# The residual sum as a DMA that adds x from DRAM to the gated tile, with a ring of eight gated tiles

## The edit

`add(i)` no longer runs an addition on GpSimd. GpSimd issues a DMA that reads the same tile of x from DRAM (the input in layer 0, the output tensor after it) and adds it to the gated tile in SBUF; SyncE then stores the gated tile. The ring of gated tiles has 8 places, not 2, with a semaphore for each place, and `gating` waits for the store of eight tiles before. The place of a loaded x is free once the tile is normalised, and a load in a later layer waits for the store of that tile in the layer before.

```diff
--- before.py
+++ after.py
@@ -25,6 +25,7 @@
 N_RING = 18
 NORM_RING = 12
 NORM_LEAD = 10
+GATED_RING = 8
 STAT_LEAD = 20
 LOAD_LEAD = 23
 PREP_FIRST = 16
@@ -59,7 +60,7 @@
         normed = sb("normed", [P, NORM_RING, ROWS], F32)
         n_hi = sb("n_hi", [P, N_RING, ROWS], F16)
         n_lo = sb("n_lo", [P, N_RING, ROWS], F16)
-        gated = sb("gated", [P, 2, ROWS], F32)
+        gated = sb("gated", [P, GATED_RING, ROWS], F32)
 
         stats = sb("stats", [P, 3, TURN], F32)
         stats_turned = sb("stats_turned", [P, 3, TURN], F32)
@@ -84,7 +85,7 @@
         gated_ready = sem("gated_ready")
         magnitudes = sem("magnitudes")
         kept = sem("kept")
-        summed = sem("summed")
+        summed = [sem(f"summed{r}") for r in range(GATED_RING)]
 
         stats_ready = sem("stats_ready")
         turned = sem("turned")
@@ -97,7 +98,7 @@
         hi_ready = sem("hi_ready")
         lo_ready = sem("lo_ready")
         x_loaded = [sem(f"x_loaded{r}") for r in range(X_RING)]
-        stored = [sem(f"stored{r}") for r in range(X_RING)]
+        stored = [sem(f"stored{r}") for r in range(GATED_RING)]
 
         w_loaded = [sem(f"w_loaded{j}") for j in range(tiles + 2)]
         w_summed = sem("w_summed")
@@ -142,13 +143,17 @@
                 layer, t = divmod(j, per_layer)
                 src = x_dram if layer == 0 else out_dram
                 if j >= X_RING:
-                    sp.wait_ge(stored[j % X_RING], 16 * (j // X_RING))
+                    sp.wait_ge(normed_ready, j - X_RING + 1)
+                if layer > 0:
+                    before = j - per_layer
+                    sp.wait_ge(stored[before % GATED_RING], 16 * (before // GATED_RING + 1))
                 sp.dma_start(xs[:, j % X_RING, :], src[t // tiles, t % tiles]).then_inc(x_loaded[j % X_RING], 16)
 
             def store_x(i):
                 t = i % per_layer
-                sp.wait_ge(summed, i + 1)
-                sp.dma_start(out_dram[t // tiles, t % tiles], xs[:, i % X_RING, :]).then_inc(stored[i % X_RING], 16)
+                r = i % GATED_RING
+                sp.wait_ge(summed[r], 16 * (i // GATED_RING + 1))
+                sp.dma_start(out_dram[t // tiles, t % tiles], gated[:, r, :]).then_inc(stored[r], 16)
 
             def load_w(q):
                 if q >= tiles + 2:
@@ -172,8 +177,8 @@
                 if LOAD_LEAD <= i + LOAD_LEAD < total:
                     load_x(i + LOAD_LEAD)
                 store_x(i)
-            for r in range(X_RING):
-                sp.wait_ge(stored[r], 16 * len(range(r, total, X_RING)))
+            for r in range(GATED_RING):
+                sp.wait_ge(stored[r], 16 * len(range(r, total, GATED_RING)))
 
         @block.tensor
         def _(pe):
@@ -226,7 +231,7 @@
 
             def magnitude(i):
                 act.wait_ge(gated_ready, i + 1)
-                nc.scalar.activation(banks[:, i % tiles, :], gated[:, i % 2, :], ACT.Abs).then_inc(magnitudes, 1)
+                nc.scalar.activation(banks[:, i % tiles, :], gated[:, i % GATED_RING, :], ACT.Abs).then_inc(magnitudes, 1)
 
             def normalise(j):
                 b = batch_of[j]
@@ -276,17 +281,17 @@
             def gating(i):
                 e = i % tiles
                 dve.wait_ge(gates, i + 1)
-                if i >= 2:
-                    dve.wait_ge(summed, i - 1)
-                nc.vector.tensor_tensor(gated[:, i % 2, :], normed[:, i % NORM_RING, :], banks[:, e, :],
+                if i >= GATED_RING:
+                    dve.wait_ge(stored[i % GATED_RING], 16 * (i // GATED_RING))
+                nc.vector.tensor_tensor(gated[:, i % GATED_RING, :], normed[:, i % NORM_RING, :], banks[:, e, :],
                                         ALU.mult).then_inc(gated_ready, 1)
 
             def keep(i):
                 layer, e = i // per_layer, i % tiles
                 dve.wait_ge(magnitudes, i + 1)
                 nc.vector.scalar_tensor_tensor(
-                    out=gated[:, i % 2, :], in0=banks[:, e, :], scalar=threshold[:, layer:layer + 1],
-                    in1=gated[:, i % 2, :], op0=ALU.is_ge, op1=ALU.mult).then_inc(kept, 1)
+                    out=gated[:, i % GATED_RING, :], in0=banks[:, e, :], scalar=threshold[:, layer:layer + 1],
+                    in1=gated[:, i % GATED_RING, :], op0=ALU.is_ge, op1=ALU.mult).then_inc(kept, 1)
 
             def statistics(j):
                 dve.wait_ge(x_loaded[j % X_RING], 16 * (j // X_RING + 1))
@@ -414,9 +419,11 @@
                 nc.gpsimd.tensor_scalar(shift, mean, std_inv, -1.0, ALU.mult, ALU.mult).then_inc(coef_ready, 1)
 
             def add(i):
+                layer, t = divmod(i, per_layer)
+                src = x_dram if layer == 0 else out_dram
+                r = i % GATED_RING
                 pool.wait_ge(kept, i + 1)
-                nc.gpsimd.tensor_tensor(xs[:, i % X_RING, :], xs[:, i % X_RING, :], gated[:, i % 2, :],
-                                        ALU.add).then_inc(summed, 1)
+                nc.gpsimd.dma_start(gated[:, r, :], src[t // tiles, t % tiles], accum_op=ALU.add).then_inc(summed[r], 16)
 
             def limit_piece(q):
                 layer, e = divmod(q, tiles)
```

## What the kernel has to compute

```python
def _conv_ref(coeffs, W, b, threshold):
    gate = jax.nn.sigmoid(jnp.einsum('bcnd,ed->bcne', coeffs, W) + b)
    gated = coeffs * gate
    return jnp.where(jnp.abs(gated) < threshold, 0.0, gated)

# _gn: mean and variance over groups of 32 channels and the 128 positions of a sample
for layer in range(4):
    x = x + _conv_ref(_gn(x), W[layer], b[layer], threshold[layer])
```

## The kernel as it stood

| what | value |
|---|---|
| time, median of 3 executions | 2791.91 us (2791.82 to 2795.43) |
| the profiled execution: its time, its span | 2793.44 us, 2791.6 us |
| TensorE busy (matmuls) | 2667.5 us, 96% of the span |
| ScalarE busy | 1764.9 us, 63% |
| VectorE busy | 1505.9 us, 54% |
| GpSimd busy | 965.3 us, 35% |
| DMA: data moved, share of 16 engines | 287.52 MB, 31.4% for loads and stores |

### Profiler output for the unedited kernel

One profiled execution on the slowest core, in us unless ns is written; L12 is line 12 of the kernel. 1 busy time (PEld: TensorE's weight loads), 2 busy tenths in 40 slices (PEclk: granted clock), 3 DMA queues, 4 the chain that ended last, 5 costly groups with the idle time before them and its releaser, 6 DMA issues.

```text
span 2791.6 us, 34919 instructions
## 1 busy us (share of the span) xinstructions
PE 2667.5 (96%) x12288; PEld 1204.4 (43%) x12288; DVE 1505.9 (54%) x2868; ACT 1764.9 (63%) x3650; POOL 965.3 (35%) x813
## 2 busy tenths in 40 slices
PE   0579999999999999999999999999999999999998
PEld 0234444444444444444444444444444444444444
DVE  1275555565554665555555555566555555555542
ACT  2176666666666676666666666666666666666663
POOL 1133333433333343333333333344333333333332
PEclk9889999999999999999999999999999999999999
DMA  4033333333332333333333333333333333333311
GB/s 151 1 106 110 109 106 99 113 114 113 106 99 98 113 121 114 113 107 111 101 103 109 110 109 106 99 110 117 113 106 99 106 99 106 99 104 100 104 63 53
DMA packets 152527, 287.52 MB, mean 103 GB/s; under 512 B 17184, under 2 KB 17184, under 8 KB 152352
## 3 DMA queue, kind: packets, MB, share of 16 engines
q1 hardware_dynamic: 152352, 285.30, 31.4%
HBM read 151.01 MB, written 134.22 MB: 102 GB/s over the span
## 4 chain that ended last, share of the span: by engine, by line
PE 93%; issue 4%; ACT 1%; POOL 1%; DVE 0%; DMA 0%; POOLq 0%; SPq 0%
PE banks L184 93%; ACT normed L238 1%; POOL w_hi L434 0%; ACT n_hi L247 0%; ACT w_hi L215 0%; ACT banks L223 0%; DMA w_hi<-w_t 0%; POOL w_max L425 0%; POOL coef_turned L412 0%; DVE stats L296 0%; POOL w_max L428 0%; ACT banks L229 0%; DVE n_lo L320 0%; POOL coef_turned L414 0%; DVE gated L287 0%
## 5 line engine op out<-in xcount | busy, mean ns | idle before, releaser
L184 PE MATMUL banks<-n_hi,w_hi 128*128 128x512 f16 x4096 | 1558.2, 380 | 116.8 <-DVE n_lo L320 78.4
L184 PE MATMUL banks<-n_lo,w_hi 128*128 128x512 f16 x4096 | 1557.8, 380 | 0.0
L184 PE MATMUL banks<-n_hi,w_lo 128*128 128x512 f16 x4096 | 1557.4, 380 | 0.0
L418 POOL TENSOR_TENSOR xs<-xs,gated 128x512 f32<-128x512 f32 x512 | 829.7, 1620 | 1361.2 <-DVE gated L287 1358.8
L238 ACT ACTIVATE normed<-xs,coef 128x128 f32<-128x128 f32 x2048 | 857.7, 496 | 226.6 <-DVE coef L314 226.6
L223 ACT ACTIVATE banks<-banks,bias,z_scale 128x512 f32<-128x512 f32 x512 | 381.9, 746 | 649.6 <-PE banks L184 649.6
L281 DVE TENSOR_TENSOR gated<-normed,banks 128x512 f32<-128x512 f32 x512 | 350.2, 684 | 603.5 <-ACT banks L223 603.4
L184 PEld LDWEIGHTS banks<-n_hi,w_hi 128*128 128x128 f16 x4096 | 401.6, 98 | 608.1 <-DVE n_lo L320 83.3
L184 PEld LDWEIGHTS banks<-n_hi,w_lo 128*128 128x128 f16 x4096 | 402.0, 98 | 487.0 <-issue 6.6
L184 PEld LDWEIGHTS banks<-n_lo,w_hi 128*128 128x128 f16 x4096 | 401.7, 98 | 484.2 <-issue 4.0
L287 DVE SCALAR_TENSOR_TENSOR gated<-banks,threshold,gated 128x512 f32<-128x512 f32 x512 | 380.0, 742 | 308.8 <-ACT banks L229 308.8
(11 more groups left out here) (26 smaller groups left out, 149.6 us busy)
## 6 DMA issues: line engine op xcount, KB each, us to landing
out_t<-xs SPq DMA_DIRECT2D x512, 256.0 KB, 2.0
xs<-out_t SPq DMA_DIRECT2D x384, 256.0 KB, 2.8
xs<-x_t SPq DMA_DIRECT2D x128, 256.0 KB, 2.9
landing<-w_t SPq DMA_DIRECT2D x24, 512.0 KB, 3.8
w_hi<-w_t SPq DMA_DIRECT2D x4, 512.0 KB, 7.3
w_lo<-w_t SPq DMA_DIRECT2D x4, 512.0 KB, 8.2
bias<-b_t SPq DMA_DIRECT2D x1, 16.0 KB, 7.1
threshold<-thr_t SPq DMA_DIRECT2D x1, 2.0 KB, 6.7
```

Source lines behind the costliest of these rows:

```text
L184: last = nc.tensor.matmul(banks[:, e, :], w[:, half, e, k * P:(k + 1) * P], n[:, j, :], start=(k == 0 and w is w_hi and n is n_hi), stop=( ...
L418: nc.gpsimd.tensor_tensor(xs[:, i % X_RING, :], xs[:, i % X_RING, :], gated[:, i % 2, :], ALU.add).then_inc(summed, 1)
```

## Expected

TensorE was taken to set the pace from about 176 us to the last product. The kernel before, 2791.9 us, plus some 3 us at the end gave 2795 us, 8 times in 10 between 2791 and 2799.

## On the chip

New time over old: 1.0015, so close to no change.

Over 20 runs of each, the changed kernel took 2798.34 us (median; 2795.09 to 2800.17) and the kernel before 2794.32 us (2791.82 to 2796.04): a ratio of 1.0015, 95% interval 1.0009 to 1.0022, or 4.0 us more. The profiled execution has a span of 2796.2 us against 2791.6 us, 4.6 us more.

A forecast was written before the change was run, and what follows sets the result against it.

The forecast's parts named there:

- The middle stays as it is, because TensorE sets the pace there.: Mid-kernel: TensorE busy for all 600 us, 5.18 us per tile; nothing the change touches feeds it directly, so no time change.
- An adding transfer costs about twice a plain one, and the DMA share rises to about 0.7.: DMA engines in mid-kernel: a plain transfer costs about 0.88 us, an adding one perhaps twice; share from 0.34 to about 0.7.
- The feared case: Mid-kernel: adding transfer costs five plain ones, 6.16 us per tile against 5.18, 3285 us in all; chance of slower 0.18.
- The deeper ring and the moved wait are off the path.: Gating product's wait, mid-kernel: moves from the sum two tiles back to the store eight back, 41 us for a few us.
- At the end an issue and a landing of 4 to 5 us replace 1.34 us, so the end comes 3 us later.: After the last threshold product: issue of 1 to 2 us plus landing of 2.8 us replace the addition's 1.34 us.
- Store and ending take 3.06 us, as before.: Kernel's end, after the last addition at 2788.54 us: store and ending take the remaining 3.06 us of the 2791.6.

## Looking back

### Why the prediction was right

The main cause of the 4.0 us is the end of the program, behind the last threshold product. That stretch grew from 4.40 to 8.31 us, by 3.9 us, while the 2595.18 us between the starts of the eleventh sigmoid and of the last one stayed the same to the hundredth. With the last two sums moved to VectorE and the other 510 left to the adding DMA, the stretch was 3.18 us and the kernel took 2791.59 us against 2793.77 us of the kernel before (ratio 0.9992, interval 0.9982 to 1.0001): the loss was gone. That the stretch was 1.2 us shorter than before the change comes half of VectorE's faster sum and half of the shorter waits of SyncE.

- *The middle stays as it is, because TensorE sets the pace there.* Right. TensorE is busy for 600 of 600 us at a granted clock of 1.00 in both kernels. That GpSimd's busy time fell from 965.3 to 583.8 us was worth nothing.
- *An adding transfer costs about twice a plain one, and the DMA share rises to about 0.7.* Right: 31.6% of the engines for the adding queue against 16.5% with a copy in its place, 1.9 times; the share in mid-kernel is 0.67. The feared case, five times a plain transfer and a kernel bound by DMA, is far off.
- *The deeper ring and the moved wait are off the path.* Right: with the ring of eight alone the kernel took 2793.29 us against 2793.20 us, and with the wait moved too, in the changed kernel, the middle is the same 2595.18 us.
- *At the end an issue and a landing of 4 to 5 us replace 1.34 us, so the end comes 3 us later.* Right for this term: 1.37 us from the threshold product to the last store became 4.49 us, 3.1 us more. Its parts were off, and it is luck that they made up for each other: the issue, put at 1 to 2 us without a row behind it, took 0.86 us, and the landing, put at the 2.8 us of a plain load, came 4.2 us after the start of the issue. One adding DMA in the kernel before, for the last tile alone, made the end 3.2 us longer and the time 3.7 us. The Trainium skill, "DMA: Bandwidth & Descriptors", section "Anatomy of one DMA — SWDGE (gpsimd) path", gives 2.0 us plus the bytes over 436 GB/s for a DMA from GpSimd, which would be an estimated 2.6 us for 256 KB. The trace of the kernel whose DMAs copy x in place of adding it has 2.9 us, near it; the adding one's has 4.5 us in mid-kernel, and what the adding costs isn't in that formula.
- *Store and ending take 3.06 us, as before.* This is the term that was missed. The forecast took the end of the program for fixed. SyncE's part became shorter by 0.6 us, from 2.9 to 2.3 us after its store's issue, as it waits for the stores of 8 places and not 25 (4 wait instructions, not 12). But then everyone waits for GpSimd: DRAIN, its last instruction in the program, lasts 7.8 us and ends 1.4 us after SyncE is done. Before, it had ended 0.1 us after GpSimd's last addition. So this part went from 3.0 to 3.8 us, 0.8 us more. Together: 3.1 + 0.8 = 3.9 us.

The shares of the two were parted by runs. With the last sum alone back on GpSimd the landing is gone from the path, and the end was 6.64 us in place of 8.31; the kernel still took 2795.53 us against 2793.20 us, as the DRAIN ran to 2.7 us after SyncE. With the adding DMA in the last layer alone, 128 of them, the DRAIN ended before SyncE, and the end was 6.70 us (2795.41 us against 2793.77 us). With a copy in place of the sum the landing was 1.3 us shorter and the end not shorter at all, 8.31 us (2797.04 us against 2793.20 us). The two overlap, so either one alone still costs 2.2 to 2.3 us of the 3.9, and taking away one gives back less than half.

The predicted 2795 us was the 2791.91 us of three runs plus 3 us. Over 20 runs the kernel before is at 2794.32 us, 2.4 us higher, and the change adds 4.0 us, not 3; the 2798.34 us lie within the range of 2791 to 2799, near its upper end, mostly because of that base. These 2.4 us are no part of the mechanism. What moves the base is the start: in the eight profiled executions of all these kernels the eleventh sigmoid began anywhere from 187.39 to 190.01 us, in no order of the number of adding DMAs, and from there to the last one it was 2595.17 or 2595.18 us each time.

What stays open is what GpSimd does in its DRAIN. That it grows with the number of DMAs that GpSimd issued is read from three counts (1, 128, 512) and from no more, and what each adds isn't settled: 7.7 ns from one count to the next, if the DRAIN's end is taken from the end of the last issue, but with 511 of them and all landed it still ran for 5.0 us after GpSimd's last addition, 9.8 ns for each.

### What to carry to other kernels

Where one engine is busy through the whole middle, read a change from the two ends: how much work stands behind that engine's last instruction, on whichever engine and queue. A sum moved from an engine to a DMA trades 1.3 us for a landing of over 4 us in the last tile, and the last tiles can be given back to an idle engine (here VectorE, 0.69 us) while the rest keep the DMA. A GpSimd that issued hundreds of DMAs should finish its part 5 to 7 us before the program's end, and the instructions at the program's end are where to look whether it does.

### What the runs showed that was not expected

- GpSimd's DRAIN at the end of the program isn't a constant. It was over within 0.1 us of the last addition when GpSimd had issued no DMA, and ended 3.0, 4.0 and 7.0 us after the end of GpSimd's last issue with 1, 128 and 512 of them. The Trainium skill, "VectorE: DVE Perf Modes", section "The DRAIN you can't avoid", tells of DRAINs that the runtime puts around a program, on all five engines, which take a constant 12 ns or so. Those here carry a line of the kernel itself, and only SyncE's, with 7 ns, is near that figure. The DRAINs of ScalarE and VectorE (631 and 791 ns) end with their engine's last operation; GpSimd's takes 7834 ns, 6.96 us of it after its last issue.
- An adding transfer of 256 KB takes 1.9 times the DMA engines' time of a copying one (31.6% against 16.5%) and lands 1.6 us later (4.5 against 2.9 us).
- The waits for the stores at the end cost SyncE time one by one. Before the change ten of its 12 wait instructions ran after the last store had landed, 0.6 us in all; in the changed kernel one of 4 does. Where GpSimd's DRAIN was over in time, with the last two sums on VectorE, the span ended 2.4 us after the last store's issue and not 3.0 us.
